# Experts on an eight-slot ring of weight chunks, y1 kept in DRAM, and the shared down projection moved beside the combination and the last norm

**Profile.** How to read it: one execution, slowest core, us unless ns; L and a number is a source line. 1 busy time by engine, 2 the same in 40 slices (tenths; PEclk the granted TensorE clock), 3 DMA queues, 4 the chain that set the end, 5 groups by cost and what they waited for, 6 DMA issues and landing times.

```text
span 2247.0 us, 26728 instructions; the slowest of 8 cores (2193.1 to 2247.0 us)
## 1 busy us (share of the span) xinstructions
PE 1649.6 (73%) x11516; PEld 969.0 (43%) x11668; DVE 734.6 (33%) x905; ACT 567.4 (25%) x768; POOL 346.5 (15%) x464
## 2 busy tenths in 40 slices
PE   5989778788888767866899786864768466983830
PEld 2444344444443333322346463743645454653610
DVE  2546646666664435000122010211111210111148
ACT  1213367677773011000000111122111211122110
POOL 2200000000000002100001020344112530234000
PEclk9999989889999888988788798975989578985965
DMA  8899686475857935899846978825976379734754
GB/s 140 155 159 112 83 112 88 63 104 75 100 73 197 128 60 94 87 123 122 149 83 102 236 133 197 200 89 101 214 166 192 59 145 221 157 136 76 183 191 178
DMA packets 71669, 296.86 MB, mean 132 GB/s; under 512 B 36464, under 2 KB 36848, under 8 KB 47536
## 3 DMA queue, kind: packets, MB, share of 16 engines
q0 software_dynamic: 60048, 263.56, 67.0%
q1 hardware_dynamic: 11504, 31.59, 4.2%
HBM read 578.29 MB, written 96.99 MB: 301 GB/s over the span
## 4 chain that ended last, share of the span: by engine, by line
PE 46%; DMA 23%; DVE 10%; issue 7%; another core or an unknown queue 6%; ACT 5%; POOL 2%; POOLq 0%; DVEq 0%; ACTq 0%; SPq 0%
PE pd L918 7%; DMA Ygt<-y1d,idxall 6%; PE pG L889 5%; PE pQ L692 5%; DMA wd<-wdn_b 5%; PE pU L898 4%; DVE rec L1320 4%; ACT F L977 4%; PE pd L860 4%; PE AOps L765 4%; PE pc L786 3%; PE Sps L736 3%; DMA y1d<-ybf 3%; PE pG L818 3%
## 5 line engine op out<-in xcount | busy, mean ns | idle before, releaser
L918 PE MATMUL pd<-wd,hT 128*128 128x0 bf16 x1936 | 247.5, 275 | 139.2 <-DMA wd<-wdn_b 70.8
L1407 DVE TENSOR_TENSOR hT<-gs,pU 128x512 bf16<-128x512 bf16 x121 | 83.1, 687 | 756.8 <-PE pU L898 648.1
L977 ACT ACTIVATE F<-Sps 128x1024 bf16<-128x1024 f32 x288 | 289.0, 1024 | 125.3 <-PE Sps L743 125.3
L999 ACT ACTIVATE gs<-pG 128x512 bf16<-128x512 f32 x143 | 85.2, 597 | 797.9 <-PE pG L889 475.7
L889 PE MATMUL pG<-ygT,gu 128*128 128x0 bf16 x1936 | 212.4, 259 | 59.4 <-issue 36.1
L1320 DVE RECIPROCAL rec<-AOps 64x1024 f32<-64x1024 f32 x32 | 209.8, 6555 | 117.0 <-PE AOps L765 117.0
L918 PEld LDWEIGHTS pd<-wd,hT 128*128 128x128 bf16 x1936 | 124.2, 101 | 264.1 <-DMA wd<-wdn_b 71.3
L898 PE MATMUL pU<-ygT,gu 128*128 128x0 bf16 x1936 | 202.2, 250 | 26.1 <-issue 25.8
L736 PE MATMUL Sps<-QTA,KTA 70*128 70x512 bf16 (+3 forms) x768 | 186.7, 347 | 12.7 <-DMA QTA<-qx_b 10.5
L765 PE MATMUL AOps<-F,VA 128*128 128x512 bf16 (+3 forms) x728 | 180.5, 350 | 20.3 <-ACT F L977 6.2
L889 PEld LDWEIGHTS pG<-ygT,gu 128*128 128x128 bf16 x1936 | 163.9, 105 | 72.1 <-DMA gu<-wgu 24.9
(11 more groups left out here) (186 smaller groups left out, 1521.0 us busy)
## 6 DMA issues: line engine op xcount, KB each, us to landing
gu<-wgu POOLq DMA_DIRECT2D x85, 1024.0 KB
wdn_b<-wdn POOLq DMA_DIRECT2D x32, 1408.0 KB, 28.2
wd<-wdn_b POOLq DMA_DIRECT2D x32, 1408.0 KB
wgu_b<-wgu POOLq DMA_DIRECT2D x14, 1024.0 KB, 51.3
gu<-wgu_b POOLq DMA_DIRECT2D x14, 1024.0 KB
wqT<-wqt POOLq DMA_DIRECT2D x8, 1024.0 KB, 47.0
woT<-wot POOLq DMA_DIRECT2D x16, 512.0 KB, 6.2
ACC<-xo SPq DMA_DIRECT2D x8, 1024.0 KB, 13.9
```

The lines of the kernel that those rows point to most:

```text
L918: i = e.matmul(pd[m % 3][:].shape_from_register(shapes[1 + a]), hT[fc][:, 128 * a:128 * (a + 1)], wd[d % 2][:, 512 * fc:512 * (fc + 1)] .s ...
L977: e.activation(F[G % 4][:], Sps[G % 2][:], AF.Exp).then_inc(s_ae, 1)
```

**Starting point.**

| what | us |
|---|---|
| median of 3 runs | 2232.24 (2208.76 to 2236.19) |
| the profiled execution, its own time | 2248.79 |
| its span on the slowest core | 2247.0 |
| TensorE busy | 1649.6 (73%) |
| VectorE busy | 734.6 (33%) |
| end of the shared gate and up products | 1099 |
| end of the shared down product | 1197 |
| stretches of the eight experts | 1197 to 1490, 1561 to 1751, 1816 to 2009, 2074 to 2159 |
| stretches of the overflow instances | 1490 to 1561, 1751 to 1816, 2009 to 2074 |
| combination and last norm | 2159 to 2247 |

**Task.**

```python
x = layernorm(x + attention(x))        # 32 heads of 64, 8 KV heads, window 1024
# feed-forward on y1 = x
probs = softmax(y1 @ gate_w.T); top 2 of 8 experts, weights normalised -> gates
g = einsum('td,edf->etf', y1, w_gate)  # w_gate, w_up: [8, 2048, 1408] f32
u = einsum('td,edf->etf', y1, w_up)
down = einsum('etf,efd->etd', silu(g) * u, w_down)
routed = einsum('te,etd->td', gates, down)
shared = silu(y1 @ sw_gate) * (y1 @ sw_up) @ sw_down
out = layernorm(y1 + routed + shared)
```

**Patch.**

- Expert gate and up chunks go through a ring of 8 buffers in one order over the shared expert and all eight experts. The overflow instances have two buffers of their own (go), and down weights have three. Gathered rows have three buffers.
- The f32 y1 is stored to DRAM (y1f) tile by tile as it is made; its 8 tiles of SBUF become ring buffers. The first eight chunk loads wait for one of these stores each.
- The bf16 copies in DRAM of 14 gate and up chunks are gone; the copies of the down weights are all made before the output projection.
- The down weights of the experts and the stores of the shared hidden columns (htd) are issued by SyncE's queue.
- The shared down product moves to the end, behind the last instance. TensorE makes it tile by tile in 7 PSUM banks, while VectorE adds it, the two rows of pk and y1f, and takes the statistics. The last scale and shift goes from VectorE to ScalarE. The shared hidden columns are read back from DRAM.

The core of the diff:

```diff
-NPRE0, NPRE1, NPRE2 = 8, 28, 34
-PRE_GU = [(e, NF - 1) for e in range(NE)] + [(e, 5) for e in range(2, NE)]
-NPRE = 4 * NE + len(PRE_GU)
+NPRE0, NPRE = 8, 4 * NE
+RGU, RGO, RWD, RYG = 8, 2, 3, 3
...
-    ygT = [sb(f"ygT{i}", RA + 16384 * ((i + 1) % 2), [128, ND * CAP], BF16)
+    ygT = [sb(f"ygT{i}", (RA, 162816)[i], [128, ND * CAP], BF16)
            for i in range(2)]
-    hTs = [sb(f"hTs{i}", 67584 + 2048 * i, [128, TC], BF16)
-           for i in range(NF)]
-    hT = [sb(f"hT{i}", 67584 + 1024 * i, [128, CAP], BF16)
+    hT = [sb(f"hT{i}", 26624 + 1024 * i, [128, CAP], BF16)
           for i in range(NF)]
-    Ygt = [sb(f"Ygt{i}", 90112 + 4096 * i, [128, D], BF16) for i in range(2)]
+    gu = [sb(f"gu{i}", 43008 + 8192 * i if i < 3 else
+             100352 + 8192 * (i - 3), [128, 32 * 128], BF16)
+          for i in range(RGU)]
+    wd = [sb(f"wd{i}", (67584, 78848, RE)[i], [128, NF * 512], BF16)
+          for i in range(RWD)]
+    Ygt = [sb(f"Ygt{i}", (90112, 94208, 206848)[i], [128, D], BF16)
+           for i in range(RYG)]
     gs = [sb(f"gs{i}", 98304 + 1024 * i, [128, 512], BF16) for i in range(2)]
-    gu = [sb(f"gu{i}", RD + 8192 * i, [128, 32 * 128], BF16)
-          for i in range(4)]
-    wd = [sb(f"wd{i}", RE + 11264 * i, [128, NF * 512], BF16)
-          for i in range(2)]
+    hst = [sb(f"hst{i}", 141312 + 2048 * i, [128, TC], BF16)
+           for i in range(2)]
+    go = [sb(f"go{i}", RD + 8192 * i, [128, 32 * 128], BF16)
+          for i in range(RGO)]
+    Dsb = [sb(f"Dsb{i}", 190464 + 4096 * i, [128, D], BF16)
            for i in range(4)]
-    rload = [sb(f"rload{i}", RD + 8192 * i, [128, 2 * D], BF16)
+
+
+    hTs = sb("hTs", 43008, [128, NF * TC], BF16)
+    swd = [sb(f"swd{i}", 100352 + 11264 * i if i < 3 else RD,
+              [128, NF * 512], BF16) for i in range(4)]
+    fin = [sb(f"fin{i}", (RA, RA + 8192, 162816, 171008)[i], [128, D], F32)
+           for i in range(4)]
+    rload = [sb(f"rload{i}", 67584 + 8192 * i, [128, 2 * D], BF16)
              for i in range(3)]
...
+    psd = pG + pU + pd
...
-    def load_gu(e, pos, fc):
...
+    def load_gu(e, k):
+        b = k % RGU
+        if k < RGU:
+            e.wait_ge(s_y1f[k], 16)
         else:
+            e.wait_ge(s_eu, v_done(*chunk_at(k - RGU)))
+        pos, fc = chunk_at(k)
+        r = 128 * (NF * (ORDER[pos - 1] if pos else NE) + fc)
+        e.dma_start(gu[b][:], WGU[r:r + 128, :]).then_inc(s_gu[b], 16)
+
+    def load_go(e, o):
+        if o >= RGO:
+            w, fc = (o - RGO) // NF, (o - RGO) % NF
+            e.wait_ge(s_eu, v_done(ORDER.index(NE + w) + 1, fc))
+        b = o % RGO
+        for h in range(2):
+            e.indirect_dma_start(
+                go[b][:, 2048 * h:2048 * (h + 1)], None, WGU_H,
+                IOA(spidx[:, 2 * o + h:2 * o + h + 1], 0),
+                bounds_check=bound["gu"], oob_is_err=False
+            ).then_inc(s_go[b], 16)
 
     def load_down(e, pos, q):
...
+        d = 4 * (pos - 1) + q
+        b = d % RWD
+        if d >= RWD:
+            e.wait_ge(s_ed, d_done(d - RWD))
+        inst = ORDER[pos - 1]
+        if inst >= NE:
+            c = 6 * NF + 4 * (inst - NE) + q
+            e.indirect_dma_start(
+                wd[b][:], None, WDN_B, IOA(spidx[:, c:c + 1], 0),
+                bounds_check=bound["wd"], oob_is_err=False
+            ).then_inc(s_wdo[b], 16)
+        else:
             n = 4 * inst + q
             e.wait_ge(s_wcx[n % 4], 16 * (n // 4 + 1))
+            e.dma_start(wd[b][:], WDN_B[128 * n:128 * (n + 1), :]
+                        ).then_inc(s_wd[b], 16)
 
     def gather(e, pos, a):
         g = 4 * (pos - 1) + a
-        if g >= 2:
-            e.wait_ge(s_gtp, 2 * (g - 1))
+        if g >= RYG:
+            e.wait_ge(s_gtp, 2 * (g - RYG + 1))
         c = col(pos) + a
         e.indirect_dma_start(
-            Ygt[a % 2][:], None, Y1D, IOA(idxall[:, 2 * c:2 * c + 1], 0),
+            Ygt[g % RYG][:], None, Y1D,
+            IOA(idxall[:, 2 * c:2 * c + 1], 0),
             bounds_check=bound["y1"], oob_is_err=False
-        ).then_inc(s_gt[a % 2], 16)
+        ).then_inc(s_gt[g % RYG], 16)
...
-            pool_casts(e, NPRE0 + (NPRE1 - NPRE0) * n // 8,
-                       NPRE0 + (NPRE1 - NPRE0) * (n + 1) // 8)
+            pool_casts(e, NPRE0 + (NPRE - NPRE0) * n // 8,
+                       NPRE0 + (NPRE - NPRE0) * (n + 1) // 8)
         e.wait_ge(s_omm, 4)
         e.dma_start(LTb[:], LTRI).then_inc(s_lt, 16)
-        pool_casts(e, NPRE1, NPRE2)
-        e.wait_ge(s_omm, 2 * NT)
-        for fc in range(4):
-            load_gu(e, 0, fc)
-
...
+        for k in range(RGU):
+            load_gu(e, k)
+
 
         e.wait_ge(s_tki, 16)
         e.wait_ge(s_rtl, 32)
...
-        for fc in range(4, NF):
-            load_gu(e, 0, fc)
-            pool_casts(e, NPRE2 + 2 * (fc - 4), NPRE2 + 2 * (fc - 3))
-        pool_casts(e, NPRE2 + 2 * (NF - 4), NPRE)
+        for k in range(RGU, NF):
+            load_gu(e, k)
         e.wait_ge(s_tkl, 16)
+        for a in range(RYG):
+            gather(e, 1, a)
         e.wait_ge(s_rd, R_SPI)
...
+        for o in range(RGO):
+            load_go(e, o)
+        for c in range(3, NF):
+            if 5 <= c < 9:
+                g = c - 5 + RYG
+                gather(e, g // 4 + 1, g % 4)
+            load_gu(e, c + RGU)
+
+
+        for pos in range(1, NP):
+            if pos >= 2:
                 for a in range(4):
-                    scatter(e, pos, a)
-            if pos + 1 < NP:
-                for fc in range(4, NF):
-                    load_gu(e, pos + 1, fc)
-                    if fc in (7, 9) and pos + 2 < NP:
-                        gather(e, pos + 2, (fc - 3) // 2)
+                    scatter(e, pos - 1, a)
+            if spilled(pos):
+                for q in range(RWD):
+                    load_down(e, pos, q)
+            for c in range(NF):
+                if c in (3, 5, 7, 9):
+                    g = 4 * pos + (c - 3) // 2 + RYG
+                    if g < 4 * NI:
+                        gather(e, g // 4 + 1, g % 4)
+                if spilled(pos):
+                    o = NF * (ORDER[pos - 1] - NE) + c + RGO
+                    if o < 3 * NF:
+                        load_go(e, o)
+                elif chunk(pos, c) + RGU < NF * (NE + 1):
+                    load_gu(e, chunk(pos, c) + RGU)
+                elif c in (3, 4, 5, 7):
+                    n = (3, 0, 1, 2)[(3, 4, 5, 7).index(c)]
+                    e.wait_ge(s_eu, v_done(pos, c))
+                    r = 128 * (4 * NE + n)
+                    e.dma_start(swd[n][:], WDN[r:r + 128, :]
+                                ).then_inc(s_swd[n], 16)
+            if spilled(pos):
+                for q in range(RWD, 4):
+                    load_down(e, pos, q)
+        for a in range(4):
+            scatter(e, NP - 1, a)
...
+        for t in range(NT + 1):
+            if t < NT:
+                e.wait_ge(s_ybf, t + 1)
+                e.dma_start(Y1D[128 * t:128 * (t + 1), :], ybf[:]
+                            ).then_inc(s_y1d, 16)
+            if t >= 1:
+                e.wait_ge(s_gd, t)
+                e.dma_start(Y1F[128 * (t - 1):128 * t, :], ACC[t - 1][:]
+                            ).then_inc(s_y1f[t - 1], 16)
+        for q in range(RWD):
+            load_down(e, 1, q)
+        for fc in range(NF):
+            if fc == 3:
+                e.wait_ge(s_tks, 256)
+                e.dma_start(idxall[:], TAB.rearrange("(p a) c -> p (a c)",
+                                                     p=128)
+                            ).then_inc(s_tkl, 16)
+            e.wait_ge(s_eh, 2 * (fc + 1))
+            e.dma_start(HTD[fc], hst[fc % 2][:]).then_inc(s_hst[fc % 2], 16)
+        load_down(e, 1, 3)
+        for pos in range(2, NP):
+            if not spilled(pos):
+                for q in range(4):
+                    load_down(e, pos, q)
+
+
+        last = v_done(NP - 1, NF - 1)
+        e.wait_ge(s_eu, v_done(NP - 2, NF - 1))
+        for t in range(2):
+            e.dma_start(fin[t][:], Y1F[128 * t:128 * (t + 1), :]
+                        ).then_inc(s_yl[t], 16)
+        e.wait_ge(s_eu, last)
+        e.wait_ge(s_hst[0], 16 * 6)
+        e.wait_ge(s_hst[1], 16 * 5)
+        e.dma_start(hTs[:].rearrange("p (f c) -> p f c", c=TC),
+                    HTD.rearrange("f p c -> p f c")).then_inc(s_hl, 16)
+        for t in range(2, 4):
+            e.dma_start(fin[t][:], Y1F[128 * t:128 * (t + 1), :]
+                        ).then_inc(s_yl[t], 16)
         for a in range(4):
             e.wait_ge(s_sc[a], 16 * NI)
+        for t in range(NT + 3):
+            if t < NT:
+                if t >= 3:
+                    e.wait_ge(s_fs, 2 * (t - 2))
+                e.dma_start(rload[t % 3][:],
+                            PK[256 * t:256 * (t + 1), :]
+                            .rearrange("(p j) d -> p (j d)", j=2)
+                            ).then_inc(s_rl[t % 3], 16)
             if t >= 3:
```

(176 more changed lines are left out.)

193 lines of the change are left out of this document (56 added, 137 removed).

**Forecast.** From 1099 us on, either TensorE waits for weights or one engine works while DMA engines idle. Tail 73, shared gate and up 45 and experts 100 sum to 218 us less: 2014, predicted as 2015 us, range 1955 to 2090.

**Effect.** The edit saved 11.9% of the run time.

The kernel after takes 1969.22 us (median of 10 runs), the one before 2234.63 us beside it; the ratio is 0.8811, 95% interval 0.8762 to 0.8861. The profiled execution took 1954.43 us with a span of 1952.6 us. I had forecast 2015 us, a ratio of 0.903; the gain is larger by 46 us.

The account below looks back on a forecast made before the run.

Parts of the forecast that it names:

- the three places named: Tail (shared down product and combination) 73 us less net, shared gate and up chunks 45 less, experts some 100 less.
- the term for the experts: Experts: some 100 us less over the 962, as loads run on through down products and overflow instances.
- 45 of 57 us of waiting: Shared gate and up chunks: of 57 us of waiting, 45 were expected to go.
- two reasons why the shared expert's waits would go: Shared gate and up: eight chunks lie ready and no casts run beside them; 45 us less.
- The fear that 24 more copies in attention would delay it: Attention: 24 casts pushed in delay it; with starved down weights and gathers, time ends near 2260 us; slower given 0.01.
- The waits for down weights that it set out from: Experts: waits for down weights are 71 and 55 us; basis of some 100 us less.
- the depth of the ring lets loads run on: Experts: loads now run on through down products and overflow instances, for some 100 us less.
- overflow instances would stay at about 60 us: Overflow instances: a two-slot ring with two indirect loads per chunk keeps them at about 60 us.
- The DMA floor: Experts: DMA engines were busy some 660 of the 962 us, a floor that still leaves room.
- The end: Shared down product and combination: 108 us together instead of 186, 78 less, 5 going back to transposes that move ahead.
- 11 to 12 us per tile: Shared down product at the end: TensorE's need per tile, against near 10.5 us for VectorE.
- the DMA engines idle beside that product: Shared down product: TensorE is full while the DMA engines idle, at a DMA share of 0.22.

**Why the prediction was right, and where its sum was off.**

The forecast was 2015 us, in a range of 1955 to 2090, and 1969 us was measured (2235 before): the direction and the three places named were right, and a fourth was missed. The 46 us that the forecast was short are about the missed one; the term for the experts came out right by luck, as two things that it left out cancel.

**The main cause.** Most of the gain is TensorE waiting less, for weights above all. As means of the four cores that the stages are read from (4 to 7) the span went from 2204 to 1935 us, 270 less. Of these some 170 are waits of TensorE: 52 us for chunks of the shared expert, 29 for y1 tiles beside the output projection, and 87 in the experts, where its idle time fell from 270 to 183 us. Two causes are shown by runs. With the copies of weights taken out of the way of the y1 stores and of the shared expert, and nothing else changed, the kernel before took 2146 in place of 2241 us, 94 us less on the slowest core. On the four cores it was 73 us: 110 less ahead of the experts (10 of them because two of these cores had had a lower clock in the shared down product), 39 more in them, as 14 chunks are read as f32 again. On the same four cores the new buffers and queues then take the experts from 962 to 827 us, 135 less: 62 of these came back as a loss when the ring alone was cut from eight chunks to four. The other 74 belong to the overflow instances' own buffers, their down weights now read from the bf16 copy, the third down and gather buffers, the second queue and the new order of issue together, and no run takes these apart. Overlapping the shared down product with the combination gives the remaining 62 us, as 171 became 109.

**Ahead of the experts: the missed term.** The prediction took 45 of 57 us of waiting for the shared expert's chunks off and nothing before them. Measured were 64 us there (232.8 to 168.3) and 34 us beside the output projection (164.9 to 131.3). The step that failed is that the copies were looked at only where they run beside the weight loads. Six of them also ran beside the first norm, where a small store is on the path: ScalarE waited 55 us on one core for the store of y1 in bf16, and TensorE 35 us for ScalarE. With the copies all in attention TensorE's wait was 5.9 us. The row for that wait stood in the same list of the slowest core before as those that the sum used:

```profile
PE ptc L379 <- ACT ybf L988: 36.4, 3, 16.9
```

The prediction gave two reasons why the shared expert's waits would go, eight chunks ready and no copies beside them. Either was enough: the waits were gone in the kernel before without gate and up copies, with four buffers, and they stayed gone in the kernel after with the old copies put back. But those copies then held up the first gather, for which TensorE waited 86 us. The shared stretch gave more than its waits because its matmuls ran faster as well: on core 7 the granted clock was 0.85 before and 0.97 after, and TensorE was busy for 171 and 159 us. The fear that 24 more copies in attention would delay it did not come true; the output projection started at 700 us either way. Its number was also too high: 20 of these 24 ran there before, so only four were added.

**The experts: right in sum, by two terms that were not in it.** 100 us less were forecast, 97 measured (923.7 to 827.0). But reading 14 chunks as f32 again costs 38 us (923.7 to 962.1 in the kernel before without those copies), and the prediction gave no price for it; the new buffers and queues gained 135 us and not 100. The waits for down weights that it set out from fell from 156 to 32 us as means of the four cores, but those for the overflow instances' chunks rose from 7 to 83. That the depth of the ring lets loads run on is shown by the cut to four buffers only in sum: the waits for transfers in the experts were 161 us with four and 155 with eight, and the rest of the 62 us was short stalls without a named cause and 26 us more of TensorE's busy time. That overflow instances would stay at about 60 us was right: 62, 61 and 57 us on the slowest core, against 71, 65 and 65. They are paced by GpSimd, which issues two indirect loads per chunk, at 0.99 us each with gaps of 0.27, so some 2.5 us for a chunk; for long stretches it waits for no buffer, and the loads land 2.3 us after their issue in the median of core 7. Its timeline on core 7 after, start and duration in us, within the second overflow instance:

```profile
1501.17 0.99 POOL L471 DMA_INDIRECT go<-wgu,spidx  x1 [0.27 <-issue]
1502.43 0.99 POOL L471 DMA_INDIRECT go<-wgu,spidx  x1 [0.27 <-issue]
```

**The DMA floor.** That 660 busy microseconds of DMA engines in a stretch of 962 left room was right, but the floor is near now: three experts in a row run at a DMA share of 1.00 with 202 GB/s, and TensorE is busy for 203 of 249 us. The page "DMA: Bandwidth & Descriptors" of the Trainium skill says in its section "SWDGE vs HWDGE vs iDMA" that each DMA engine takes the software and the hardware queues in turn. By that, down weights from SyncE's queue need not wait out the chunks queued by GpSimd; the trace agrees: on core 7 within the experts the 1.4 MB pieces of down weights landed 15.5 us after their issue in the median, and the 1 MB chunks in GpSimd's queue 36.0 us. TensorE's longest wait for down weights is 6.0 us, where it was 20.1 us with all loads in one queue. The third buffer has its part in that: with two, the longest wait was 11.1 us on core 7. No run changed the queue alone.

**The end: right.** 186 us were to become 108, and 5 more were to come back as moved transposes. On the four cores 182 us became 109, and 171 became 109 once the copies were early. The reason was half wrong: TensorE was given 11 to 12 us per tile, and took 79 us for eight. The estimate went by the slowest core before, where the whole shared down product had a granted clock of 0.81 and a matmul took 437 ns; at 1.00 it takes 379 ns. The prediction also called the DMA engines idle beside that product, at a share of 0.22. That is its second half; in the first, from 1099 to 1150 us, the share was 0.78. VectorE sets the pace with 10.1 us per tile. With ten elevenths of TensorE's product left out for seven of the eight tiles the end took 110 us, the same. The chain of the end, from the load of the shared hidden columns through the first tile to the last scaling on ScalarE (start and duration in us; pG and pU are the PSUM banks that the product goes to):

```profile
1813.97 39.89 DMA hTs<-htd
1853.91 7.70 PE pG L999 x22
1861.60 4.76 PE pU L999 x22
1866.39 0.70 DVE fin L1511
1867.11 2.36 DVE fin L1520
1869.50 2.36 DVE fin L1520
1871.89 2.48 DVE bns L1550 x4
...
1946.15 2.09 ACT fin L1100
```

The load takes 39.9 us behind other traffic and lands 16 us after TensorE's last matmul for the experts at 1838; then comes the first tile's product, and VectorE starts on the rows of pk 29 us after 1838. Eight times 10.1 follow.

**What to carry to other kernels.**

Before a ring is made deeper, look at what else the DMA engines are doing beside the stretch that waits: moving and dropping optional copies alone gave 94 us here, with three lines changed. List the small stores and gathers that a critical engine waits for and keep bulk copies out of their time and out of the queue ahead of them. And price a change of buffers by what the stretch gives back, not by one wait: with one buffer fewer for down weights the waits for them rose by 50 us on one core, the other waits fell by as much, and the experts took 18 us more; with four chunks in the ring in place of eight the waits for chunks rose by 84 us on that core, and the waits for all transfers by 6 in the mean.

**What the runs showed of the hardware.**

- Bulk copies delay a small transfer far more than its own size suggests. On core 7 before, the 512 KB stores of y1 landed 4.5 us after their issue in the median, but with copies of 1 to 1.4 MB in flight one took 33.5 us, and ScalarE waited 31.0 us for it. With the old schedule of copies put back on the kernel after, a gather of 512 KB behind 12 such copies took 43.9 us to land, where those of the same stretch took at most 6.5 us without them, and it was issued 74 us later in the stretch.
- TensorE's granted clock can differ from core to core in the same work. In the shared down product of the kernel before, TensorE was full on every core; cores 2 to 5 had a granted clock of 0.81 throughout, between the two levels of 1.2 and 2.4 GHz (0.50 and 1.00), and a mean of 436 ns for a matmul, and cores 0 and 1 had 1.00 and 379 ns. The stretch ahead does not tell them apart: TensorE was busy for 32 and 31 of every 50 us at 0.77 and 0.76 on core 0, and for 30 and 28 at 0.83 and 0.80 on core 2. In both runs without the copies of gate and up chunks all eight cores took 379 ns. What decides it is not shown by these runs.
- VectorE's adding from PSUM beside a busy TensorE cost it nothing that can be seen: the mean of one addition was 680 ns with the whole product and 679 ns with the short one.
